# A ring of five for the transposed queries and keys, and the gates spread over twenty positions: one block of a mLSTM cross-attention and a feed-forward net

## The chip, the core and the metric

The kernel runs on one core of a Trainium2 chip. The metric is the device time of one execution in microseconds (us); the times of several executions and a profile of one are given. A core has TensorE (matmuls, called PE in the profile, with its weight loads as PEld), VectorE (DVE), ScalarE (ACT), GpSimd (POOL) and SyncE (SP, which here issues every DMA). Each engine works through its own instructions in order, and semaphores tie them together.

## The reference

Two parts follow each other, each with a residual. `B` is 8, `S` is 1024, the width is 512, with 8 heads of 64.

```python
# per sequence: q = layernorm(x), k = v = ctx
ig, fg = (concat(q, k, v) @ igate_w.T + igate_b).T, (... fgate ...).T
log_f = log_sigmoid(fg);  cs = cumsum(log_f)
log_D = where(tril, cs[:, :, None] - cs[:, None, :], -inf) + ig[:, None, :]
D = exp(log_D - max(log_D, -1))
C = (qh @ kh.T) / sqrt(64) * D
h = C / (maximum(abs(C.sum(-1)), exp(-max_log_D)) + 1e-6) @ vh
x = x + layernorm(h) * ln_scale

# feed-forward on all 8192 rows; weights are integers with a scale per 128 rows
h = layernorm(layernorm(x)) * gamma + beta
y = silu(h @ dequant(fc1_q, fc1_scales) + fc1_bias)
x = x + 0.5 * (y @ dequant(fc2_q, fc2_scales) + fc2_bias)
```

## The kernel before

The rows are cut into 64 chunks of 128 (`NS`). Four sequences run side by side (`SIDE`), so a group is four chunks, one of each sequence, and 16 groups (`NB`) pass; a state of each sequence is carried from chunk to chunk, so each chunk has a part inside (scores with a decay matrix) and a part from the state.

The order of the work is written out by hand. A slot `s` belongs to a chunk and has 16 positions (`POS`); every engine's program walks over slots and positions and does at each what is listed for it there. The FFN is a second stream through the same positions: 256 units (`NU`), 16 for each group of 512 rows, each unit 4 positions long and made of 128 of the 2048 hidden columns. `unit_at` says which unit is at a position; the first starts at position `LAGP`, so 84 positions after slot 0 began. At one position PE does two matmuls of the first layer (`fc1`, line 758; the activations are split in a high part `hhi` and a low part `hlo`) and three of the second for the unit three before (`fc2`, line 773). ScalarE and VectorE take turns in emptying the first layer's PSUM (lines 387, 396 and 620): PE's part `k` waits for the emptying of part `k - 2`. POOL adds the halves (line 318) and forms the low part of the result (line 308).

A chunk goes through these stages in slot `s` (and, as `b = s - 1`, in the slot after):

- normalised `x` and `ctx` are transposed on PE three slots ahead (lines 795 and 801) and copied into `qT` and `kT`, rings of four chunks (VectorE copies `kT`, line 647; ScalarE `qT`, line 406);
- in every fourth slot, the gate slot, the gates of the next four chunks are computed at positions 4 to 10: two sets of matmuls (lines 830 and 838), then on VectorE a logarithm by a series (`log_forget`, lines 533 to 552), two running scans (`running`, 554 to 563), and the operands of the exponent matrix (`sides`, 565 to 582), then exponents on ScalarE, three transposes and two small matmuls on PE (857 and 859), and the factors `fac` and `dec` (lines 715 to 717). They use `dmat` as room for their tables, so all of it lies between two uses of that buffer;
- state part (line 849, copied to `hint` at 447), exponents (868, then Relu and Exp at 465 and 468, masked by POOL at 343), scores (877), the product (VectorE, line 727), and `h` (811) in the slot after;
- `h` is divided by its normaliser, normalised, added to `x` and normalised twice more (lines 586 to 701); the result `hn` is transposed (884), copied to `hstage` (472), scaled by `gamma` and shifted by `beta` (415), and split into `hhi` (424) and `hlo` (653);
- the state is updated (820, 612), and `x` after the first part goes to a scratch tensor in DRAM and is loaded again at the end of the FFN unit that needs it.

All chunk stages share one pair of PSUM banks (`bank`), so each waits until the stage ahead of it has been emptied. The first FFN weights are loaded and converted from slot -3, three pieces a slot, the second from slot 3; they use `ybuf` and `rin`, which the FFN uses later. `load_in` brings one chunk at a time into `xin` and `cin`: it waits until the chunk ahead has been transposed.

## Time and profile before

| | |
|---|---|
| runs | 2075.92, 2074.83, 2075.59 us; median 2075.59 |
| the profiled execution | 2077.81 us, its span 2076.0 us |
| PE busy | 1845.7 us, 89% |
| VectorE / ScalarE / POOL busy | 69% / 53% / 57% |
| mean granted clock of PE | 0.928 |

The span reaches from the first to the last instruction of the profiled execution. A granted clock of 1.00 is full speed of PE, 0.5 half of it. An engine's busy share is a mean over stretches that differ, so the rows below look at single stretches: the timeline of one engine has start, duration, engine, line, operation, what it writes and reads, and in square brackets the idle time just before and what ended it.

### The profile page before, as it was taken

The numbers are of one execution on the slowest core, as the hardware profiler recorded it, in microseconds if no ns is written. First come the engines' busy times: TensorE is split into PE (matmuls) and PEld (weight loads), VectorE is DVE, ScalarE is ACT, GpSimd is POOL, SyncE is SP. The second block draws the span as 40 slices with busy tenths as digits, with TensorE's granted clock in tenths as the row PEclk, the third lists the DMA queues.
The fourth block names the chain that finished last, engine by engine and source line by source line (L and its number), as shares of the span: only waits on it lengthen the run. The fifth ranks groups of instructions, "written<-read, shape, count | busy, mean of one in ns | idle before, by whom it ended". The sixth has DMA issues, their size and how long they took to land.

```text
span 2076.0 us, 31561 instructions
## 1 busy us (share of the span) xinstructions
PE 1845.7 (89%) x10629; PEld 1413.2 (68%) x10629; DVE 1442.1 (69%) x2912; ACT 1108.4 (53%) x1868; POOL 1185.1 (57%) x1107
## 2 busy tenths in 40 slices
PE   3658889899898989989898998989899898999999
PEld 2546667677676767767676776767677676767777
DVE  3566677777776777777677777767767776776654
ACT  2334546455564645646464564646556464655654
POOL 0335757566564656646465665646566464655654
PEclk9676989899898989989899998989999898999999
DMA  4233222021121212112121211202121120212010
GB/s 130 69 109 104 65 81 72 26 92 52 46 72 49 85 36 92 52 46 72 42 91 36 92 51 47 72 28 89 52 89 49 51 72 26 92 42 71 27 66 21
DMA packets 100032, 132.75 MB, mean 64 GB/s; under 512 B 11440, under 2 KB 44272, under 8 KB 99872
## 3 DMA queue, kind: packets, MB, share of 16 engines
q1 hardware_dynamic: 99872, 130.73, 19.6%
q8 instruction: 86, 1.41, 0.3%
q14 instruction: 74, 0.61, 0.1%
HBM read 97.14 MB, written 33.55 MB: 63 GB/s over the span
## 4 chain that ended last, share of the span: by engine, by line
PE 65%; DVE 14%; POOL 5%; issue 5%; ACT 5%; DMA 2%; DVEq 2%; SPq 1%; POOLq 0%; ACTq 0%
PE zpsum L773 24%; PE ypsum L758 21%; PE bank L811 5%; PE bank L877 3%; DVE dmat L727 3%; PE bank L868 2%; PE bank L849 2%; PE bank L884 2%; POOL ybuf L318 2%; POOL ylo L308 2%; PE bank L801 1%; PE bank L820 1%; ACT vhalf L396 1%; PE bank L795 1%; PE bank L830 1%
## 5 line engine op out<-in xcount | busy, mean ns | idle before, releaser
L308 POOL TENSOR_TENSOR ylo<-ybuf,yhi 128x512 fp32r<-128x512 f32 x256 | 353.5, 1381 | 514.1 <-ACT yhi L401 514.1
L758 PE MATMUL ypsum<-hhi,w 128*128 128x512 f32 x1024 | 470.0, 459 | 69.1 <-DVE vhalf L620 58.4
L758 PE MATMUL ypsum<-hlo,w 128*128 128x512 f32 x1024 | 420.6, 411 | 0.0
L773 PE MATMUL zpsum<-w2h,yhi 128*128 128x512 f32 x1024 | 417.0, 407 | 0.7 <-POOL ylo L308 0.7
L773 PE MATMUL zpsum<-w2l,yhi 128*128 128x512 f32 x1024 | 417.1, 407 | 0.0
L773 PE MATMUL zpsum<-w2h,ylo 128*128 128x512 f32 x1024 | 414.6, 405 | 0.0
L318 POOL TENSOR_TENSOR ybuf<-ybuf,vhalf 128x512 f32<-128x512 f32 x256 | 328.8, 1284 | 110.3 <-DVE vhalf L620 110.3
L387 ACT ACTIVATE ybuf<-ypsum,b1c,s1c 128x512 f32<-128x512 f32 x256 | 199.1, 778 | 332.3 <-PE ypsum L758 201.2
L758 PEld LDWEIGHTS ypsum<-hhi,w 128*128 128x128 f32 x1024 | 201.9, 197 | 172.9 <-DVE vhalf L620 66.2
L626 DVE SCALAR_TENSOR_TENSOR ybuf<-tbuf,ybuf 128x512 f32<-128x512 f32 x256 | 205.3, 802 | 117.4 <-ACT tbuf L392 112.5
L620 DVE SCALAR_TENSOR_TENSOR ybuf<-ypsum,s1c,ybuf 128x512 f32<-128x512 f32 x256 | 191.5, 748 | 115.7 <-PE ypsum L758 77.8
L392 ACT ACTIVATE tbuf<-ybuf 128x512 f32<-128x512 f32 x256 | 159.8, 624 | 193.9 <-POOL ybuf L318 193.8
L773 PEld LDWEIGHTS zpsum<-w2h,yhi 128*128 128x128 f32 x1024 | 202.1, 197 | 48.2 <-issue 1.1
L773 PEld LDWEIGHTS zpsum<-w2l,yhi 128*128 128x128 f32 x1024 | 202.0, 197 | 47.8
L773 PEld LDWEIGHTS zpsum<-w2h,ylo 128*128 128x128 f32 x1024 | 201.6, 197 | 46.4
L758 PEld LDWEIGHTS ypsum<-hlo,w 128*128 128x128 f32 x1024 | 204.6, 200 | 22.7
L396 ACT ACTIVATE vhalf<-ypsum,s1c 128x512 f32<-128x512 f32 x256 | 173.4, 677 | 61.5 <-PE ypsum L758 61.5
L401 ACT ACTIVATE yhi<-ybuf 128x512 fp32r<-128x512 f32 x256 | 160.9, 628 | 80.3 <-DVE ybuf L626 80.2
L620 DVE SCALAR_TENSOR_TENSOR vhalf<-ypsum,s1c,vhalf 128x512 f32<-128x512 f32 x256 | 189.5, 740 | 12.0 <-PE ypsum L758 9.5
L811 PEld LDWEIGHTS bank<-vaug,dmat 128*128 128x128 f32 x1024 | 124.0, 192 | 6.0 <-ACT qT L406 1.3
L490 DVE TENSOR_SCALAR xin<-xin,xmv 128x512 f32<-128x512 f32 x64 | 48.8, 763 | 113.2 <-POOL xmv L300 113.2
L811 PE MATMUL bank<-vaug,dmat 128*128 128x65 f32 x1024 | 122.0, 272 | 0.5 <-ACT qT L406 0.5
(148 smaller groups left out, 2740.3 us busy)
## 6 DMA issues: line engine op xcount, KB each, us to landing
xin<-in_x_dram SPq DMA_DIRECT2D x64, 256.0 KB, 2.9
cin<-in_ctx_dram SPq DMA_DIRECT2D x64, 256.0 KB, 3.0
vaug<-in_ctx_dram SPq DMA_DIRECT2D x64, 256.0 KB, 3.3
hstage<-in_x_dram SPq DMA_DIRECT2D x64, 256.0 KB, 3.4
resid_scratch<-hx SPq DMA_DIRECT2D x64, 256.0 KB, 2.0
rin<-resid_scratch SPq DMA_DIRECT2D x64, 256.0 KB, 4.4
out_dram<-rin SPq DMA_DIRECT2D x64, 256.0 KB, 3.7
ybuf<-in_L_ffn_fc_q_dram SPq DMA_DIRECT2D x16, 256.0 KB, 3.7
```

What stands on the lines that cost most here:

```text
L308: pool.tensor_tensor(ylo[:, (u - 1) % YD, :], ybuf[:, (u - 1) % 2, :], yhi[:, (u - 1) % YD, :].bitcast(F32), ALU.subtract).then_inc(ylo_re ...
L318: pool.tensor_tensor(ybuf[:, u % 2, :], ybuf[:, u % 2, :], vhalf[:, :], ALU.add).then_inc(v_ready, 1)
L387: act.activation(ybuf[:, u % 2, :], ypsum[0][:, :], ACT.Identity, bias=b1c[:, j:j + 1], scale=s1c[:, j:j + 1]).then_inc(part_act, 1)
L392: act.activation(tbuf[:, :], ybuf[:, (u - 1) % 2, :], ACT.Tanh, scale=0.5).then_inc(pre_ready, 1)
L396: act.activation(vhalf[:, :], ypsum[0][:, :], ACT.Copy, scale=s1c[:, 2 * NJ + j:2 * NJ + j + 1]).then_inc(part_act, 1)
L401: act.activation(yhi[:, (u - 1) % YD, :], ybuf[:, (u - 1) % 2, :], ACT.Copy).then_inc(yhi_ready, 1)
L620: dve.scalar_tensor_tensor(out=acc, in0=ypsum[1][:, :], scalar=s1c[:, k * NJ + j:k * NJ + j + 1], in1=acc, op0=ALU.mult, op1=ALU.add).then ...
L626: dve.scalar_tensor_tensor(out=y, in0=tbuf[:, :], scalar=1.0, in1=y, op0=ALU.add, op1=ALU.mult).then_inc(y_ready, 1)
L727: dve.tensor_tensor(dv, dv, bank[:, :, :], ALU.mult).then_inc(s_["scored"], 1)
L758: last = pe.matmul(ypsum[k % 2][:, :], w1[:, k, j * P:(j + 1) * P], ht[:, n % 2, k, :], start=ht is hhi, stop=ht is hlo)
L773: last = pe.matmul(zpsum[m][:, :], yt[:, u % YD, ms], wt[:, j, :], start=(j == 0 and t == 0), stop=(j == NJ - 1 and t == 2))
L811: last = pe.matmul(bank[:, e, pr * VW:(pr + 1) * VW], dmat[:, e, pr, :], vaug[:, pr, e * VW:(e + 1) * VW], start=True, stop=True)
```

## The change

Nothing of the computation changes. The parts are:

- every chunk stage has, for each of the four chunks of a group (`k` = 0 to 3), its own slot offset and position (`STAGE`, `due`); `qT` and `kT` are rings of five chunks, so a chunk can be transposed one slot earlier, and the fourth chunk's exponents are computed at the end of the slot ahead;
- the gates of a group are computed in the last slot of the group ahead, in steps of one or two VectorE operations at positions 3 to 14, and end at positions 1, 6 and 7 of the slot after. They have tables of their own (`gates`, which lie under `rside`). The values leave PSUM through ScalarE with the bias and the first Abs and Relu in one operation;
- the first five chunks are loaded at the start, into room that `hhi` and `hlo` will use later, and so are the first pieces of both FFN weights; the second weights are converted from slot -1;
- `beta` is multiplied with the first FFN weights once, and added to the first bias; the transposed `hn` is scaled straight out of PSUM into `hhi` and `hlo`, in four pieces each, and `hstage` falls away;
- `kT` is copied, and `hn` formed, on ScalarE; the residual is formed in `xres`, which is loaded at position 11 and stored from position 9;
- the FFN starts at position 88; two warming matmuls in place of one stand at each position ahead of it, from slot -1.

```diff
-LAGP = 84
+RING = 5
+EARLY = 5
+STAGE = {
+    "T": ((-4, 0), (-4, 1), (-4, 0), (-5, 14)),
+    "arg": ((0, 9), (0, 8), (0, 7), (-1, 15)),
+    "exp": ((0, 10), (0, 9), (0, 8), (0, 0)),
+    "mask": ((0, 11), (0, 10), (0, 9), (0, 1)),
+    "inter": ((0, 6), (0, 6), (0, 5), (0, 6)),
+    "hint": ((0, 7), (0, 7), (0, 6), (0, 7)),
+    "score": ((0, 11), (0, 10), (0, 9), (0, 8)),
+    "weigh": ((0, 12), (0, 11), (0, 10), (0, 9)),
+    "h": ((0, 14), (0, 13), (0, 12), (0, 12)),
+    "hout": ((0, 15), (0, 14), (0, 13), (0, 13)),
+    "kg": ((1, 3), (1, 2), (1, 4), (1, 2)),
+    "upd": ((1, 4), (1, 3), (1, 5), (1, 3)),
+    "state": ((1, 5), (1, 4), (1, 6), (1, 4)),
+    "hT": ((2, 1), (2, 3), (2, 1), (2, 2)),
+    "hhi": ((2, 2), (2, 4), (2, 2), (2, 3)),
+    "hlo": ((2, 3), (2, 5), (2, 3), (2, 4)),
+}
+LAGP = 88
 YD = 3
 
...
+        def due(stage, s, pos):
+            for k, (off, p) in enumerate(STAGE[stage]):
+                if p == pos and (s - off) % SIDE == k and is_chunk(s - off):
+                    return s - off
+            return -1
...
+        def gates_for(s):
+            return (s + 1) // SIDE if s % SIDE == SIDE - 1 and is_chunk(s + 1) else -1
...
+            for t in range(EARLY):
+                sp.dma_start(x_of(t), xf[rows(t), :]).then_inc(l_ex[t], 16)
+                sp.dma_start(c_of(t), cf[rows(t), :]).then_inc(l_ec[t], 16)
...
+            for i in range(KT):
+                load_w1(i)
+            load_w2(0)
+            sp.dma_start(lnsc[:, :], ln_scale.rearrange("(o d) -> o d", o=1).broadcast_to([P, D])).then_inc(l_const, 16)
+            sp.dma_start(b2h[:, :], b2.rearrange("(o d) -> o d", o=1).broadcast_to([P, D])).then_inc(l_const, 16)
+            load_w2(1)
...
+                    if pos == 2 and is_chunk(s + 5) and s + 5 >= EARLY:
+                        t = s + 5
+                        wait(sp, s_["qT_psum"], t if t > EARLY else 1)
+                        sp.dma_start(xin[:, :], xf[rows(t), :]).then_inc(l_x, 16)
+                        wait(sp, s_["kT_psum"], t if t > EARLY else 1)
+                        sp.dma_start(cin[:, :], cf[rows(t), :]).then_inc(l_ctx, 16)
...
+                    if pos == 9 and is_chunk(b):
+                        wait(sp, s_["r_ready"], s)
+                        sp.dma_start(resid[rows(b), :], xres[:, :]).then_inc(st_r, 16)
+                    if pos == 11 and is_chunk(s):
+                        wait(sp, st_r, 16 * s)
+                        sp.dma_start(xres[:, :], xf[rows(s), :]).then_inc(l_xr, 16)
...
+                    c = due("exp", s, pos)
+                    if c >= 0:
+                        wait(act, s_["arg_psum"], c + 1)
+                        wait(act, s_["h_psum"], c)
+                        wait(act, s_["g_base"], c // SIDE + 1)
+                        act.activation(dmat[:, :, :, :].rearrange("p e r t -> p e (r t)"), bank[:, :, :], ACT.Relu,
+                                       scale=-1.0).then_inc(s_["d_raw"], 1)
+                        act.wait_ge(s_["d_raw"], c + 1)
+                        act.activation(dmat[:, :, :, :], dmat[:, :, :, :], ACT.Exp, scale=-1.0).then_inc(s_["d_exp"], 1)
+                    t = due("T", s, pos)
+                    if t >= 0:
+                        wait(act, s_["kT_psum"], t + 1)
+                        act.activation(kT[:, :, t % RING, :], bankB.rearrange("p (k t) -> p k t", t=P), ACT.Copy
+                                       ).then_inc(s_["kT_ready"], 1)
                         wait(act, s_["qT_psum"], t + 1)
-                        act.activation(qT[:, :, t % SIDE, :], bankA.rearrange("p (k t) -> p k t", t=P), ACT.Copy
+                        act.activation(qT[:, :, t % RING, :], bankA.rearrange("p (k t) -> p k t", t=P), ACT.Copy
                                        ).then_inc(s_["qT_ready"], 1)
...
+                    c = due("hhi", s, pos)
+                    if c >= 0:
+                        k, hb = c % SIDE, c // SIDE
+                        wait(act, s_["hT_psum"], c + 1)
+                        if c == 0:
+                            act.wait_ge(l_bias, 48)
                         if k == 0:
                             wait(act, fc1_part, 4 * NJ * (hb - 1))
+                        for kt in range(KT):
+                            last = act.activation(hhi[:, hb % 2, kt, k * P:(k + 1) * P], bankA[:, kt * P:(kt + 1) * P],
+                                                  ACT.Copy, scale=gcol[:, kt:kt + 1])
+                        last.then_inc(hhi_ready, 1)
...
+                    if pos == 2 and gates_for(s) >= 0:
+                        n = gates_for(s)
+                        wait(act, s_["g_psum2"], n + 1)
+                        if n == 0:
+                            act.wait_ge(c_bias, 1)
+                        act.activation(g_e, bankA[:, 0:P], ACT.Abs, bias=bcol3[:, 1:2])
+                        act.activation(g_r, bankA[:, 0:P], ACT.Relu, bias=bcol3[:, 2:3], scale=-1.0)
+                        act.activation(g_i, bankA[:, P:2 * P], ACT.Identity, bias=bcol3[:, 0:1]
+                                       ).then_inc(s_["g_evac"], 1)
+                        act.wait_ge(s_["g_evac"], n + 1)
                         act.activation(g_e, g_e, ACT.Exp, scale=-1.0).then_inc(s_["g_exp"], 1)
+                    if pos == 7 and is_chunk(b):
+                        wait(act, s_["r_coef"], s)
+                        wait(act, s_["x1_ready"], s)
+                        wait(act, s_["upd_psum"], n_upd[s])
+                        act.activation(hn[:, :], hx[:, :], ACT.Identity, bias=omv[:, 8:9], scale=omv[:, 5:6]
+                                       ).then_inc(s_["hn_ready"], 1)
+                        act.activation(xres[:, :], hx[:, :], ACT.Identity, bias=omv[:, 7:8], scale=omv[:, 6:7]
+                                       ).then_inc(s_["r_a"], 1)
...
+                    c = due("hlo", s, pos)
+                    if c >= 0:
+                        k, hb = c % SIDE, c // SIDE
+                        wait(dve, hhi_ready, c + 1)
+                        if c == SIDE:
+                            dve.wait_ge(w_lo, NJ)
+                        for kt in range(KT):
+                            ks = slice(k * P, (k + 1) * P)
+                            last = dve.scalar_tensor_tensor(out=hlo[:, hb % 2, kt, ks], in0=bankA[:, kt * P:(kt + 1) * P],
+                                                            scalar=gcol[:, kt:kt + 1],
+                                                            in1=hhi[:, hb % 2, kt, ks].bitcast(F32),
+                                                            op0=ALU.mult, op1=ALU.subtract)
+                        last.then_inc(hlo_ready, 1)
...
+                    if pos == 3 and n >= 0:
+                        wait(dve, s_["g_exp"], n + 1)
+                        dve.tensor_scalar(g_a, g_e, 2.0, None, ALU.add)
+                        dve.drain()
+                        dve.reciprocal(g_z2, g_a)
+                    if pos == 4 and n >= 0:
+                        dve.drain()
+                        dve.tensor_tensor(g_z, g_e, g_z2, ALU.mult)
+                        dve.drain()
+                        dve.tensor_tensor(g_z2, g_z, g_z, ALU.mult)
+                    if pos == 5 and n >= 0:
+                        dve.drain()
+                        dve.tensor_scalar(g_a, g_z2, ATANH[3], None, ALU.mult)
+                        dve.drain()
+                        dve.scalar_tensor_tensor(out=g_a, in0=g_a, scalar=ATANH[2], in1=g_z2, op0=ALU.add, op1=ALU.mult)
...
+                    if pos == 8 and n >= 0:
+                        dve.drain()
+                        low = negc[:, 0:1].broadcast_to([P, P])
+                        dve.tensor_tensor_scan(g_cs, g_lf, low, 0.0, ALU.add, ALU.max)
+                        dve.drain()
+                        dve.tensor_tensor(g_i, g_i, g_cs, ALU.subtract)
+                    if pos == 9 and n >= 0:
+                        dve.drain()
+                        low = negc[:, 0:1].broadcast_to([P, P])
+                        dve.tensor_tensor_scan(g_m, g_i, low, NEG if chunk_of(SIDE * n) == 0 else mu[:, n % 2:n % 2 + 1],
+                                               ALU.max, ALU.max)
+                        dve.drain()
+                        dve.tensor_scalar(nme[:, :], g_m[:, P - 1:P], -1.0, None, ALU.mult)
+                        dve.tensor_tensor(mu[:, (n + 1) % 2:(n + 1) % 2 + 1], g_m[:, P - 1:P], g_cs[:, P - 1:P], ALU.add)
+                        dve.drain().then_inc(s_["g_max"], 1)
+                    if pos == 11 and n >= 0:
+                        dve.tensor_scalar(g_x, g_m, m_m, None, ALU.mult)
+                        dve.drain()
+                        dve.scalar_tensor_tensor(out=g_x, in0=g_i, scalar=m_a, in1=g_x, op0=ALU.mult, op1=ALU.add)
+                    if pos == 12 and n >= 0:
+                        dve.drain()
+                        dve.tensor_copy(g_hi.bitcast(F32R), g_x)
+                        dve.drain()
+                        dve.scalar_tensor_tensor(out=g_x.bitcast(F32R), in0=g_hi, scalar=m_loneg, in1=g_x,
+                                                 op0=ALU.mult, op1=ALU.add)
+                    if pos == 13 and n >= 0:
+                        dve.drain()
+                        wait(dve, s_["arg_psum"], SIDE * n)
+                        dve.tensor_scalar(lside[:, :], g_x, m_a, m_m, ALU.mult, ALU.add)
+                    if pos == 14 and n >= 0:
                         wait(dve, s_["g_fdone"], 3 * n + 1)
                         wait(dve, s_["g_tpsum"], n)
-                        dve.tensor_scalar(fl[:, :, :], mask16[:, :, :], egate[0][:, P - 1:P], None, ALU.mult
+                        dve.tensor_scalar(fl[:, :, :], mask16[:, :, :], e_mu[:, P - 1:P], None, ALU.mult
                                           ).then_inc(s_["g_fl"], 1)
-                    if pos == 10 and is_gate(s):
-                        wait(dve, s_["g_tpsum"], n + 1)
+                    if pos == 1 and s % SIDE == 0 and is_chunk(s):
+                        wait(dve, s_["h_psum"], s)
+                        dve.drain()
+                        dve.tensor_scalar(g_base, g_x, m_mneg, m_a, ALU.mult, ALU.add)
...
+                    if pos == 7 and is_gate(s):
+                        dve.tensor_tensor(rside[:, :, :], g_base.unsqueeze(1).broadcast_to([P, NH, P]),
+                                          delta[:, :].unsqueeze(2).broadcast_to([P, NH, P]), ALU.mult)
+                        dve.drain().then_inc(s_["g_base"], 1)
+                    if pos == 9 and s == -3:
+                        gate_bias()
+                        shift_halves()
+                    if pos == 9 and s == 3:
+                        shift_bias()
...
+                        for _ in range(2):
+                            pe.matmul(zpsum[0][:, 0:P], ident[:, :], ident[:, :], start=True, stop=True)
...
+                    if pos == 5 and s == 3:
+                        pe.wait_ge(w_one, NJ)
+                        pe.wait_ge(c_bhl, 1)
+                        for k in range(KT):
+                            for j in range(NJ):
+                                x0 = 2 * (k * NJ + j)
+                                last = pe.matmul(ypsum[1][:, x0:x0 + 2], w1[:, k, j * P:(j + 1) * P], bhl[:, k, :],
                                                  start=True, stop=True)
```

## Rows read from the trace of the kernel before

**Rows 1.** The chain of work that ended last, by engine, from the page:

```profile
PE 65%; DVE 14%; POOL 5%; issue 5%; ACT 5%; DMA 2%; DVEq 2%; SPq 1%; POOLq 0%; ACTq 0%
```

**Rows 2.** Stretches: length, busy us (instructions) by engine, granted clock, DMA share, GB/s:

```profile
65.95:85.73 19.78, 13.34 (x95) 11.72 (x95) 9.29 (x24) 5.80 (x9) 7.16 (x8) 0.74 0.32 107
163.29:194.06 30.77, 25.90 (x121) 18.52 (x121) 19.23 (x37) 16.91 (x30) 17.72 (x17) 0.66 0.27 87
226.72:259.46 32.74, 26.94 (x160) 20.18 (x158) 22.40 (x40) 18.14 (x32) 23.20 (x21) 1.00 0.27 89
302.53:1887.76 1585.23, 1461.52 (x8562) 1118.48 (x8561) 1158.27 (x2331) 882.51 (x1493) 947.68 (x883) 0.94 0.19 61
669.76:696.64 26.88, 25.90 (x159) 20.34 (x158) 21.57 (x41) 16.46 (x29) 19.11 (x18) 1.00 0.29 91
696.64:722.92 26.28, 25.92 (x159) 20.34 (x158) 19.26 (x37) 16.45 (x29) 17.86 (x17) 1.00 0.26 89
749.22:790.96 41.74, 34.64 (x196) 25.28 (x195) 29.40 (x65) 18.62 (x36) 18.48 (x19) 0.84 0.10 32
```

**Rows 3.** PE's timeline in the gate slot from 1113 us:

```profile
1117.81 1.07 PE L830 MATMUL bank<-qT,wg 128*32 128x512 f32 x8
...
1119.66 0.50 PE L758 MATMUL ypsum<-hhi,w 128*128 128x512 f32 x1
...
1122.16 0.40 PE L773 MATMUL zpsum<-w2h,yhi 128*128 128x512 f32 x1
1122.40 0.40 PE L773 MATMUL zpsum<-w2l,yhi 128*128 128x512 f32 x1
...
1130.40 0.80 PE L758 MATMUL ypsum<-hhi,w 128*128 128x512 f32 x1 [4.05 <-DVE vhalf L620]
...
1131.42 0.63 PE L773 MATMUL zpsum<-w2h,yhi 128*128 128x512 f32 x1
1131.85 0.63 PE L773 MATMUL zpsum<-w2l,yhi 128*128 128x512 f32 x1
...
1139.09 0.61 PE L859 MATMUL bank<-fl,sel 128*128 128x16 f32 x2 [4.07 <-DVE fl L706]
```

**Rows 4.** VectorE's timeline in the same slot:

```profile
1124.20 0.97 DVE L534 TENSOR_SCALAR dmat<-dmat 128x128 f32<-128x128 f32 x1 [0.26 <-ACT dmat L443]
...
1128.79 0.29 DVE L550 SCALAR_TENSOR_TENSOR dmat<-dmat 128x128 f32<-128x128 f32 x1
...
1131.37 0.61 DVE L555 TENSOR_TENSOR_SCAN dmat<-dmat,negc 128x128 f32<-128x128 f32 x1
...
1135.35 0.34 DVE L578 TENSOR_SCALAR lside<-dmat,cmask 128x128 fp32r<-128x128 f32 x1
```

**Rows 5.** The chain in order of time (start, us, what):

```profile
196.36 5.33 DMA rin<-in_L_ffn_fc_scales_dram
```

**Rows 6.** First gate matmul; then line 758: ns min/median/max, first and last start:

```profile
39.69 1.94 PE L830 MATMUL bank<-qT,wg 128*32 128x512 f32 x8 [0.79 <-ACT qT L406]
...
L758 PE MATMUL ypsum<-hhi,w x1024: 387/428/796, 166.3 to 2062.2; 128*128 128x512 f32 x171
```

**Rows 7.** Lines 534 and 595 on VectorE, ns min/median/max:

```profile
L534 DVE TENSOR_SCALAR dmat<-dmat x16: 214/971/972, 46.3 to 1856.9; 128x128 f32<-128x128 f32 x16
...
L595 DVE SCALAR_TENSOR_TENSOR nrm<-nrm x64: 154/874/1005, 68.7 to 1966.8; 128x8 f32<-128x8 f32 x64
```

**Rows 8.** Groups by line: busy us, mean ns of one, idle before:

```profile
L459 ACT ACTIVATE hx<-hx,omv 128x512 f32<-128x512 f32 x64 | 51.9, 811 | 13.9 <-DVE hn L701 13.5 <-issue 0.3
...
L647 DVE COPY kT<-bank 128x512 f32<-128x512 f32 x64 | 44.2, 691 | 96.3 <-PE bank L795 96.2
...
L406 ACT ACTIVATE qT<-bank 128x512 f32<-128x512 f32 x64 | 38.2, 597 | 60.2 <-PE bank L801 60.2
...
L701 DVE TENSOR_SCALAR hn<-hx,omv 128x512 f32<-128x512 f32 x64 | 35.4, 552 | 0.0
...
L331 POOL TENSOR_TENSOR w2l<-rin,w2h 128x512 fp32r<-128x512 f32 x16 | 22.2, 1386 | 1.5 <-ACT w2h L433 1.5
```

730 lines of the change are left out of this document (345 added, 385 removed).

## The prediction, made before the changed kernel was run

> **What bounds the kernel now.** I began with the chain of work that ended last: PE holds 65% of the span of 2076.0 us, VectorE 14%, POOL and ScalarE 5% each [rows 1]. PE sets the end, so the question is what keeps it from being busy at full clock. Then I cut the span into stretches [rows 2]. From 302.53 to 1887.76 us lie 13 equal groups of four slots, 1585.23 / 13 = 121.9 us each. Three slots of a group take 26.88, 26.28 and again 26.28 us, 79.4 together, with PE busy for 25.9 of each at a granted clock of 1.00. The fourth, the gate slot, takes 121.9 - 79.4 = 42.5 us on average; the one shown has a clock of 0.84. One more gate slot lies ahead of that stretch, so there are 14 under the FFN. A gate slot costs 42.5 - 26.3 = 16.2 us more than a plain one; 14 of them make 227 us.
>
> PE's timeline of one gate slot [rows 3] shows where these go. PE stands for 4.05 us before an FFN matmul that waits for VectorE's part addition, and for 4.07 us before the small matmul that waits for `fl`. After each stop the FFN matmuls start 0.43 us apart instead of 0.24 (1.2 against 2.4 GHz). VectorE's timeline [rows 4] shows the reason: steps 6 to 8 of the gates run there without a break, and the part addition, `x1` statistics and `fl` queue behind them.
>
> Split of the 16.2: waiting 4.05 + 4.07 = 8.1; gate matmuls 1119.66 - 1117.81 = 1.85 for the first set, and by an estimate from it some 1.5 for the second set, the transposes and `fl`, 3.4 in all; the rest, 4.7, is the low clock (some 23 matmuls x 0.2).
>
> Ahead of the groups the chain runs through DMA loads of the second FFN weights, one of 5.33 us in the slot shown [rows 5]. The three slots from 163.29 to 259.46 take 96.2 us where three plain ones take 79.4 [rows 2]. The first FFN matmul starts at 166.3 [rows 6].
>
> **The change, part by part.**
>
> Gates in single steps. This removes the 8.1 of waiting and the 4.7 of clock, 12.8 a group, if nothing takes their place; the 3.4 of matmuls stay (the ring of five cuts most of the first gate matmuls in two, with the same columns). What takes their place is VectorE's load. In a plain slot it is busy 19.2 us [rows 2]. The gate arithmetic, without PSUM evacuation (now ScalarE's), `g_base`, `fac` and `rside` (in the slot after), is the run from 1124.20 to 1129.08 and that from 1131.37 to 1135.69 less `g_base` (0.34), about 8.8 us [rows 4]. Off VectorE go the `kT` copy (0.69) and `hn` (0.55) [rows 8]; `hlo` in four pieces adds about 0.4. That makes 19.2 + 8.8 - 1.2 + 0.4 = 27.2 us. PE has in this slot 26.3 + 2.7 of gate matmuls - 1.5 for the transposes and exponents that moved to the neighbours, 27.5. So the two are level, and any stretching of VectorE's steps is a stall of PE.
>
> They will be stretched. The same `tensor_scalar` takes 214 ns at least and 971 ns in the middle: long where a POOL operation is under way, short where POOL is idle. `nrm` goes from 154 to 874 ns in the same way [rows 7]. Until now the gate chain ran while POOL stood still, waiting for VectorE. POOL is busy 17.9 us of a plain slot [rows 2], 0.65 of 27.5. I let each of the 11 steps meet a POOL operation with that chance and then wait half of the difference of 0.75: 11 x 0.65 x 0.375 = 2.7 us. VectorE then needs 29.9, 2.4 more than PE. Bounds: 0 (steps fall into POOL's pauses) and 0.75 (971 - 214 ns) at each of the 19 operations wider than a column, 14.3.
>
> The Trainium skill says this as a rule (SBUF — State Buffer, Who interferes with whom): VectorE in its two-port modes, or with two SBUF inputs, and GpSimd take one pair of ports as an exclusive lock, and whoever comes second stands until the first has finished. By that, with every step colliding, the sum gets the upper bound; the trace agrees where it has such pairs.
>
> New order of the chunk stages. `hn` and the residual (0.81 each on ScalarE [rows 8]) now stand one behind the other ahead of the copy of `hint` in three slots of four, and the exponent's Relu comes behind two FFN operations (each about 0.6, as the `qT` copy) where the scores are due one position later. Worked along the queues: about 1.3 us where PE's `arg` waits for `hint`, 0.6 where `score` waits for Relu, 2 us a group; bounds 0 and 5, since plain slots leave VectorE 7 us and ScalarE 10 [rows 2]. On SP the store at position 9 waits for POOL's `r_ready`, and behind it stand the load of `xres` and the output stores; `xres` is used seven positions after its load's turn, over 11 of a slot's 26 us, so I let this cost nothing; uncovered it would be a load of some 3 to 5 us a slot.
>
> So 2.4 + 2.0 = 4.4 us a group come back, and 12.8 - 4.4 = 8.4 go: 14 x 8.4 = 118 us. A group should take 113.5.
>
> Shift in the first bias. ScalarE loses the copy to `hstage` and the conversion to `hhi`, each of the size of the `qT` copy (0.60), keeps four scalings, and gets the `kT` copy, again 0.60 [rows 8]. The 0.6 saved is worth nothing, because ScalarE is busy only 16.5 us of 26.3; without that cover it would be 0.6 a slot. The price is 64 small matmuls and a few VectorE operations once, in slot 3, before the FFN. By the nearest row with full-size weights one FFN matmul starts every 0.24 us at 512 columns [rows 3]; these have two columns, so 64 of them cost from 0 to 15 us, double at the low clock. I take half of that, 7. Slot 3 waits for VectorE's gates too, so half of it is hidden.
>
> First chunks at once. Before, each of four loads waits for the transposes of the chunk ahead, and the first gate matmul starts at 39.69 [rows 6]. Afterwards the chain of one chunk is statistics, POOL's power and normalisation, about 3 us, but VectorE also waits for four constants of which SP issues two last, behind 34 other loads; so the first gate matmul at about 30 instead of 39.7: 9 us gained (0 to 14).
>
> Second weights early. They begin four slots sooner and have their own buffers, so by the FFN all are there: 96.2 - 79.4 = 16.8 us gained. Their conversion (the POOL part 1.39 [rows 8], three a slot) now lengthens slots -1 to 4, by an estimate half of 3 x 0.8 us each in the chain of one chunk: -7. The transposed `h` leaves that chain (weighing goes straight to the `h` matmuls), by an estimate 2.5 a slot (two copies of 0.6 and their matmuls) in five slots: +12. The second half of the shift work: -4. The FFN starts at position 88 instead of 84: -5, of which 2 come back as chunk work done earlier. The gates in slot 3 instead of 4 are equal in length; the pairs of warming matmuls, some 7 us of PE a slot, are hidden, as PE is busy 13.3 of 19.8 there [rows 2]; uncovered they cost up to 20. Early gain 9 - 7 + 12 - 4 - 5 + 2 = 7, with bounds of -13 and 22.
>
> **Sum.** The profiled run took 2077.8 us, 1.8 beyond its span: 2077.8 - 118 - 16.8 - 7 = 1936. The median of the runs is 2.2 lower, so I forecast 1934.
>
> **The rivals.**
>
> Steps free. VectorE's pauses take the steps in and about 1 us a group comes back: 14 x 11.8 = 165; 2075.6 - 165 - 23.8 = 1887. For it: 7 us of slack a plain slot. Against it: the gate slot itself has none.
>
> Stalls at many places. If 10 us a group return (longer queues on ScalarE and POOL, not only the collisions), 14 x 2.8 = 39: 2075.6 - 39 - 23.8 = 2013. For it: every stage has moved a position or two nearer to its user.
>
> No change in the groups: the wait only moves, 14 to 15 us return, and the result is within 0.2% of the old time, about 2075. Against it: two waits of 4 us become many of under 1 us, and the clock should stay up.
>
> Slower: the collisions with POOL decide. In the gate slot all 19 gate operations wait the full 0.75: 14.3 on VectorE, 14 beyond PE, with the 2 of the other slots 16 a group. Then a group loses 16 - 12.8 = 3.2: 2075.6 + 45 - 23.8 = 2097. It decides from 12.8 + 23.8 / 14 = 14.5 us a group on. The Trainium skill's rule named above (SBUF — State Buffer, Who interferes with whom), taken in full, ends here. For the case: 971 ns is the median [rows 7]. Against it: of two operations in a step the second starts when POOL has just been let in or held, and POOL waits for VectorE when VectorE is late.
>
> Slower by the clock. If many short waits held the clock at 1.2 GHz through the gate slot, 80 matmuls x 0.2 = 16 us a group would come back beside the 4.4: 2075.6 + 14 x 7.6 - 23.8 = 2158. The rows speak against it: from 226.72 to 259.46 PE was idle for 5.8 of 32.7 us and the clock was 1.00 [rows 2].
>
> **How the numbers follow.** Likeliest case 0.55, its own range 1892 to 1976 (its 4.4 between 1.4 and 7.4); steps free 0.24; many stalls 0.12; no change 0.03; slower 0.06 (collisions 0.04, clock 0.02). Faster by over 0.2%, about the smallest difference that can be told from none here, 0.91; within it 0.03; slower 0.06. The range goes from the case of free steps with the best start, 1887 - 15 = 1872, to that of many stalls with a start 7 us worse, 2020.
>
> **What would show it.** Right: groups of 111 to 116 us, the gate slot near 31, granted clock near 1.00, no PE wait above 2 us, VectorE near full from positions 3 to 13 of every fourth slot; slots without waits for weight loads; first FFN matmul between 145 and 175. Wrong: a mean clock still below 0.95, waits of PE for VectorE of 3 us and more, short gate operations with means of 0.8 us, or an FFN start after 185.

## The result, and the profile after

The changed kernel takes 2178.86 us (median; 2177.93 to 2179.39) against 2075.76 of the kernel before on the same chip: a ratio of 1.0496, 95% interval 1.0478 to 1.0514. It is 5% slower, where 1934 us was forecast, and outside the range. The profiled run took 2178.88 us with a span of 2177.2.

The windows of the changed kernel, with the columns of [rows 2]: the 13 groups of four slots, then the four stretches of one group from `h` matmul to `h` matmul, the gate slot last.

```profile
386.93:2052.29 1665.36, 1444.48 (x8580) 1103.42 (x8579) 1166.49 (x2328) 871.20 (x1492) 961.40 (x874) 0.97 0.18 57
386.93:421.97 35.04, 29.57 (x177) 22.85 (x176) 26.65 (x54) 18.73 (x33) 21.62 (x19) 1.00 0.14 45
421.97:450.63 28.66, 24.87 (x154) 19.42 (x153) 18.10 (x39) 15.21 (x27) 18.10 (x17) 1.00 0.25 83
450.63:479.83 29.20, 26.46 (x156) 20.76 (x155) 21.00 (x42) 15.62 (x27) 17.64 (x16) 0.94 0.21 72
479.83:516.85 37.02, 31.75 (x191) 23.13 (x192) 25.16 (x51) 18.03 (x32) 18.24 (x17) 0.91 0.13 38
```

A group takes 1665.36 / 13 = 128.1 us instead of 121.9: 6.2 more, where 8.4 less was forecast. PE is busy for 111.1 us of it (112.4 before) and idle for 17.0 (9.5 before). The clock rose from 0.94 to 0.97, and the gate slot shown takes 37.0 where 41.7 were read. The other three stretches can't be set beside plain slots one by one: the `h` matmul now stands at positions 14, 13, 12 and 12 of its slot, so they hold 18, 15 and 15 positions (36, 30 and 30 matmuls of line 863, where every slot of [rows 2] under the FFN has 32 of line 758). Together they are the 48 positions of three slots, and take 35.04 + 28.66 + 29.20 = 92.9 us where 79.4 were read: time left the gate slot and came back, with interest, in the others.

The chain of work that ended last, by engine, shows the same beside [rows 1]: no engine sets the end alone any more.

```profile
PE 29%; DVE 22%; POOL 19%; issue 14%; ACT 8%; DVEq 6%; DMA 1%; SPq 1%; POOLq 0%; ACTq 0%
```

PE's waits in the 13 groups, after (line waiting, releaser: us in all, times, longest). L959 is the update matmul, L984 the intermediate matmul, L863 the first FFN matmul, L946 the transposes of `hn`, L921 the gates, L1002 the argument, L1017 the scores. "issue" is a wait for which the view names no releaser; DVEq is VectorE's queue, here the drains behind `fac` (L823) and `rside` (L827):

```profile
PE bank L959 <- POOL hn L401: 78.7, 45, 2.4
PE bank L984 <- DVE state L709: 30.9, 14, 3.0
PE ypsum L863 <- DVE vhalf L639: 26.9, 20, 2.2
PE bank L946 <- issue: 13.0, 12, 1.1
PE bank L921 <- ACT dmat L482: 13.0, 12, 1.1
PE bank L1002 <- issue: 9.7, 22, 0.9
PE bank L1002 <- DVEq L827: 8.9, 12, 1.4
PE ypsum L863 <- DVE ybuf L639: 8.0, 18, 2.0
PE bank L1017 <- ACT dmat L482: 6.4, 15, 1.0
PE bank L946 <- ACT gates L525: 6.3, 12, 0.6
PE bank L984 <- DVEq L823: 5.2, 10, 0.6
```

Of before, the same view of 13 groups has three ([rows 3] shows one of each of the first two; the third waits for the weighing):

```profile
PE ypsum L758 <- DVE vhalf L620: 52.1, 21, 4.7
PE bank L859 <- DVE fl L706: 49.3, 13, 4.1
PE bank L884 <- DVE dmat L727: 22.2, 39, 1.0
```

The waits for `fl` and for the weighing are gone or small; of those for the part addition 26.9 + 8.0 = 34.9 us are left, none above 2.2. In their place stand many short ones, and the largest sum, 78.7 us, is one that the forecast never mentions: the update waits for `kg`, POOL's product of values and factors (line 401).

One such stop, on POOL and then on PE:

```profile
460.30 1.27 POOL L377 TENSOR_TENSOR ylo<-ybuf,yhi 128x512 fp32r<-128x512 f32 x1 [1.80 <-ACT yhi L474]
461.53 1.50 POOL L401 TENSOR_TENSOR hn<-vaug,fac 128x512 f32<-128x512 f32 x1
```

```profile
463.17 1.14 PE L959 MATMUL bank<-vaug,hn 128*64 128x65 f32 x16 [2.34 <-POOL hn L401]
...
464.83 0.63 PE L863 MATMUL ypsum<-hlo,w 128*128 128x512 f32 x1
465.26 0.63 PE L878 MATMUL zpsum<-w2h,yhi 128*128 128x512 f32 x1
```

POOL starts `kg` the moment it has finished `ylo`, with no idle time of its own; and `ylo` came late because it waits for ScalarE. PE meets the update one position after the position where `kg` is issued, and stands 2.34 us. Behind it the FFN matmuls start 0.43 us apart instead of 0.24 (1.2 against 2.4 GHz): this stop took the clock with it. Most stops at the update did not. A stop of the same length in another slot, and the stop for `state` in the gate slot:

```profile
402.75 0.69 PE L959 MATMUL bank<-vaug,hn 128*64 128x65 f32 x16 [2.35 <-POOL hn L401]
...
403.70 0.40 PE L863 MATMUL ypsum<-hlo,w 128*128 128x512 f32 x1
403.94 0.39 PE L878 MATMUL zpsum<-w2h,yhi 128*128 128x512 f32 x1
```

```profile
504.87 1.97 PE L984 MATMUL bank<-state,qT 64*128 64x65 f32 x16 [2.95 <-DVE state L709]
...
507.37 0.63 PE L863 MATMUL ypsum<-hlo,w 128*128 128x512 f32 x1
507.80 0.63 PE L878 MATMUL zpsum<-w2h,yhi 128*128 128x512 f32 x1
```

In the 13 groups PE stands ten times for `state` for 2.94 to 2.96 us, and each time the matmuls behind start 0.43 us apart. Of 23 stops of 2.34 to 2.38 us at the update six are followed by that at once and two within four matmuls, of 11 stops of 1.84 or 1.85 us none.

### The profile page after: what moved, and what is told of

Same layout as the page of the kernel before. It is cut to its first block, busy times and chain, and to the rows that moved or that the text cites. A ratio compares the mean times of both kernels' runs of the same rounds, so it can differ in the third digit from the quotient of the medians.

```text
span 2177.2 us, 32494 instructions
## 1 busy us (share of the span) xinstructions
PE 1869.1 (86%) x11117; PEld 1443.2 (66%) x11117; DVE 1462.5 (67%) x2949; ACT 1101.0 (51%) x1884; POOL 1205.1 (55%) x1107
## 4 chain that ended last, share of the span: by engine, by line
PE 29%; DVE 22%; POOL 19%; issue 14%; ACT 8%; DVEq 6%; DMA 1%; SPq 1%; POOLq 0%; ACTq 0%
PE ypsum L863 9%; PE zpsum L878 7%; POOL ybuf L388 6%; POOL ylo L377 5%; PE bank L1026 3%; ACT dmat L482 2%; PE bank L984 2%; DVEq L556 2%; DVE vhalf L639 2%; PE bank L1017 2%; DVEq L827 2%; POOL hx L384 2%; ACT yhi L474 2%; DVE hlo L695 2%; POOL dmat L432 2%
## 5 line engine op out<-in xcount | busy, mean ns | idle before, releaser
L377 POOL TENSOR_TENSOR ylo<-ybuf,yhi 128x512 fp32r<-128x512 f32 x256 | 329.3, 1286 | 537.3 <-ACT yhi L474 537.3
L863 PE MATMUL ypsum<-hhi,w 128*128 128x512 f32 x1024 | 462.1, 451 | 39.6 <-DVE vhalf L639 29.9
L388 POOL TENSOR_TENSOR ybuf<-ybuf,vhalf 128x512 f32<-128x512 f32 x256 | 339.1, 1325 | 134.0 <-DVE vhalf L639 134.0
L863 PE MATMUL ypsum<-hlo,w 128*128 128x512 f32 x1024 | 412.7, 403 | 0.0
L878 PE MATMUL zpsum<-w2l,yhi 128*128 128x512 f32 x1024 | 410.8, 401 | 0.0
L878 PE MATMUL zpsum<-w2h,ylo 128*128 128x512 f32 x1024 | 408.5, 399 | 0.0
L863 PEld LDWEIGHTS ypsum<-hhi,w 128*128 128x128 f32 x1024 | 198.3, 194 | 135.6 <-DVE vhalf L639 38.1
L652 DVE SCALAR_TENSOR_TENSOR ybuf<-ytanh,ybuf 128x512 f32<-128x512 f32 x256 | 190.5, 744 | 40.6 <-ACT ytanh L465 37.9
L465 ACT ACTIVATE ytanh<-ybuf 128x512 f32<-128x512 f32 x256 | 160.8, 628 | 108.5 <-POOL ybuf L388 107.8
L863 PEld LDWEIGHTS ypsum<-hlo,w 128*128 128x128 f32 x1024 | 199.9, 195 | 23.0
L384 POOL TENSOR_TENSOR hx<-hx,nrm 128x512 f32<-128x512 f32 x64 | 68.6, 1072 | 142.3 <-DVE nrm L682 142.3
L661 DVE TENSOR_TENSOR dmat<-dmat,bank 128x1024 f32<-128x1024 f32 x64 | 77.9, 1218 | 98.9 <-POOL dmat L432 77.5
```

Of the source, the lines that this page charges most:

```text
L377: pool.tensor_tensor(ylo[:, (u - 1) % YD, :], ybuf[:, (u - 1) % 2, :], yhi[:, (u - 1) % YD, :].bitcast(F32), ALU.subtract).then_inc(ylo_re ...
L384: pool.tensor_tensor(hv4, hv4, nrm[:, 1, :].rearrange("p (e r) -> p r e", e=2).unsqueeze(3) .broadcast_to([P, PR, 2, DH]), ALU.mult).then_ ...
L388: pool.tensor_tensor(ybuf[:, u % 2, :], ybuf[:, u % 2, :], vhalf[:, :], ALU.add).then_inc(v_ready, 1)
L465: act.activation(ytanh[:, (u - 1) % YD, :], ybuf[:, (u - 1) % 2, :], ACT.Tanh, scale=0.5).then_inc(pre_ready, 1)
L652: dve.scalar_tensor_tensor(out=y, in0=ytanh[:, (u - 1) % YD, :], scalar=1.0, in1=y, op0=ALU.add, op1=ALU.mult).then_inc(y_ready, 1)
L863: last = pe.matmul(ypsum[k % 2][:, :], w1[:, k, j * P:(j + 1) * P], ht[:, n % 2, k, :], start=ht is hhi, stop=ht is hlo)
```

## The experiments

Three theories were put against each other. **Q**: stages of one chunk now stand at successive positions, `kg` above all behind POOL's FFN work, and whichever is late stops PE. **B**: `kg` shares the buffer of `hn` and waits for its transposes. **V**: VectorE's gate steps, with POOL's collisions, are the cause. Each ratio is to the kernel before on the same chip, whose median went from 2074.35 to 2077.65 us from chip to chip; differences in us between two runs are good to some 3 us. An edit that adds lines shifts the line numbers (L959 is L961 in the first run).

**`kg` in a buffer of its own**, in three slots of four.

```diff
-kg = hn ... wait(pool, hT_psum, c)
+kg_of(c) = dmat[:, 1] (c % 4 != 2) ... wait(pool, h_psum, c + 1)
```

> Only the place of the product `kg` (values times factors, on POOL) changes: in three slots of four it is written into the unused half of `dmat` instead of `hn`, so it no longer has to wait for the transposes of `hn`; its position and its place in POOL's queue stay. Theory B (shared buffer: `kg` waits until PE has transposed `hn`): the waits of the update matmul (78.7 us in 45 updates of the changed kernel) go in the three slots, some 5.5 us a group, 14 x 5.5 = 77: about 2100 us. Theory Q (POOL's queue: `kg` stands behind the difference `ylo`, which itself waits for ScalarE): nothing changes, 2170 to 2185 us, and the update matmul still waits 1.8 to 2.4 us each time. Theory V (VectorE's gate steps set the time): also nothing.

Measured 2176.72 us (ratio 1.0476, 1.046 to 1.0492). The update waits as before:

```profile
PE bank L961 <- POOL dmat L403: 74.5, 34, 2.4
```

B is out.

**`kg` first in its slot.**

```diff
-"kg": ((1, 3), (1, 2), (1, 4), (1, 2)),
+"kg": ((1, 0), (1, 0), (1, 4), (1, 0)),   # and the own buffer
```

> The same own place for `kg`, and in the three slots `kg` is issued at position 0 of the slot, ahead of POOL's `ylo` and `v` addition, instead of positions 2 or 3; the update matmul stays where it was. Theory Q (POOL's queue): the update's waits in these slots go, 78.7 / 13 = 6.1 us a group less what the gate slot keeps (0.4), so 14 x 5.5 = 77 less: about 2100 us (2085 to 2115). Theory B expects the same here and tells itself apart in the run before. Theory V (VectorE's gate steps): PE stands elsewhere instead, 2160 to 2180 us.

Measured 2141.88 us (1.0311, 1.0295 to 1.0326): 37 less, not 77, between what Q and V gave. PE's waits of that run, from 380 to 2020 us:

```profile
PE bank L986 <- DVE state L711: 48.3, 20, 3.1
PE ypsum L865 <- DVE vhalf L641: 35.5, 43, 2.3
...
PE bank L970 <- DVE state L711: 12.7, 10, 1.6
...
PE bank L961 <- POOL hn L403: 4.2, 11, 0.4
```

The update's wait has gone in these slots (4.2 us are left, in the gate slot). Some 30 of its 74 us are back one link later, where the intermediate matmul (17 more than in the changed kernel) and the gate transposes (L970, new in the list) wait for `state`, and 9 at the part addition.

**Without the logarithm steps.** Positions 3 to 7 of VectorE's gates run for the first group alone.

```diff
-if pos == 4 and n >= 0:      # so at 3 to 7
+if pos == 4 and n == 0:
```

> Left out for all groups but the first: the ten VectorE operations of positions 3 to 7 that turn the forget gate into its logarithm (the scans and all later steps still run, on other numbers). Theory V (VectorE in the gate slot): the gate slot falls from 37 to about 31 us as forecast, 14 x 6 = 84 less, about 2095 us. Theory Q (POOL's queue before the update): only the waits in the gate slot shrink (of the intermediate matmul for `state`, 30.9 / 13 = 2.4 us a group, and part of those for the part addition, 2.1), at most 14 x 3.5 = 49 less: 2130 to 2150 us; the update's 78.7 us of waits stay.

Measured 2142.18 us (1.0304, 1.0261 to 1.0348): 37 less, 2.6 a group. The rows say which part of it is V's:

```profile
PE bank L960 <- POOL hn L401: 78.2, 45, 2.4
PE ypsum L864 <- DVE vhalf L639: 28.3, 21, 2.3
PE bank L985 <- DVE state L709: 14.9, 12, 1.6
```

Half of the wait for `state` goes; the update's stays whole, and so do the waits for `vhalf`. V holds a part of the loss, about as much as `kg` first gave back, and none of what stands at the update.

**`hint` ahead of `hn` on ScalarE.**

```diff
+c = due("hint", s, pos): copy of bank to hint
 if pos == 7 and is_chunk(b): hn, then the residual
-c = due("hint", s, pos): copy of bank to hint
```

> One move on ScalarE: the copy of `hint` goes ahead of `hn` and the residual where they stand at the same position. My forecast let this order cost 1.3 us a group. If so, 14 x 1.3 = 18 less, about 2160 us, and the issue wait of the argument matmul (9.7 us in 13 groups) goes. If the order on ScalarE costs nothing, 2174 to 2184 us. If `hn` is then late for the residual and the store, slower by some us.

Measured 2173.38 us (1.0463, 1.0447 to 1.0478), some 5 us less and hardly to be told from none, where 18 were expected if the order cost what the forecast said. The wait named "issue" at the argument matmul fell from 9.7 to 3.3 us in the 13 groups, half a us a group.

**`kg` late in the kernel before.** The one part of the change that Q names, alone:

```diff
-if pos == 15 and is_chunk(s) ...: kg of chunk s
+if pos == 3 and is_chunk(b) ...: kg of chunk b = s - 1, behind ylo and the v addition
```

> One part of the change alone, in the kernel before: POOL's `kg` goes from position 15 of its slot to position 3 of the next, behind `ylo` and the `v` addition, with the update matmul still at position 4. Nothing else moves; the gates stay in their three blocks. Theory Q (`kg` close to its user behind POOL's FFN operations): PE waits at the update as in the changed kernel, 1.7 to 2.2 us in each of 56 slots, about 110 us more: 2140 to 2230 us. Theory V (only VectorE's gate steps matter): the wait is covered, 2070 to 2095 us.

Measured 2324.91 us against 2074.35: 1.1205, 1.1182 to 1.1228, 251 us slower. PE's waits from 380 to 2200, and one plain slot of 31.12 us where [rows 2] has 26.28:

```profile
PE bank L820 <- POOL hn L324: 150.3, 46, 3.4
PE ypsum L758 <- DVE vhalf L620: 51.5, 18, 4.7
PE bank L859 <- DVE fl L706: 48.7, 13, 4.1
```

```profile
775.46:806.58 31.12, 27.47 (x159) 21.60 (x158) 19.17 (x37) 16.57 (x29) 17.87 (x17) 0.95 0.22 75
```

PE waits 3.3 us at each update, in slots that were full at a clock of 1.00; the slot loses 4.8, as PE's busy time grows by 1.5 at the lower clock. That is more than Q expected (waits of 1.7 to 2.2 us, at most 2230 us). Nothing of VectorE was touched, and the waits for `vhalf` and `fl` are what they were. Q's mechanism alone makes a kernel slower by far more than the whole change did.

**The whole chain earlier.** `kg` at position 0 in all four slots (in the gate slot in `cin`, whose load moves to position 6), the update and `state` a position earlier.

```diff
-"upd": ((1, 4), (1, 3), (1, 5), (1, 3)),  "state": ((1, 5), (1, 4), (1, 6), (1, 4)),
+"upd": ((1, 3), (1, 2), (1, 4), (1, 2)),  "state": ((1, 4), (1, 3), (1, 5), (1, 3)),
```

> The whole chain made earlier: `kg` at position 0 in all four slots (in the gate slot it is written into `cin`, whose next load moves to position 6), the update matmul one position earlier in each slot and `state` with it (two positions earlier than `kg` allowed so far in no slot). In the run with `kg` alone at position 0 PE's waits moved to the users of `state`: 4.03 us a group at the intermediate matmul and 1.06 at the gate transposes. Theory Q in its wider form (the stages `kg`, update, `state`, intermediate stand at successive positions, and whichever is late next stops PE): some 4 of these 5.1 us go, 14 x 4 = 56 less than the 2142 of that run: about 2086 (2070 to 2105). Theory V (VectorE's queue in the gate slot makes `state` late wherever it stands): the gate slot keeps its 2.5, only the other slots gain, 14 x 2.2 = 31 less: 2105 to 2120.

Measured 2123.52 us (1.0225, 1.0202 to 1.0248): 55 less than the changed kernel, but only 18 less than the run with `kg` first, where Q expected 56 and V 31; it lies above both ranges. The next links in line:

```profile
PE ypsum L869 <- DVE vhalf L645: 39.7, 44, 2.3
PE bank L990 <- DVEq L829: 28.3, 12, 2.5
```

Of the 61 us of waits for `state` in the run with `kg` first 48 went, but the intermediate matmul now waits 28.3 us for `fac` (L829), a wait of 5.2 us in the changed kernel and 6.4 in that run, and the other waits grew as well.

**Two short waits more.** The chain early, `hint` ahead of `hn`, and:

```diff
-"hT": ((2, 1), (2, 3), (2, 1), (2, 2)),   # hhi and hlo follow
+"hT": ((2, 1), (2, 3), (2, 1), (2, 3)),
```

> As the run before, and two more moves: ScalarE's copy of `hint` ahead of `hn`, and the transposes of `hn` for the fourth chunk of a group one position later (with `hhi` and `hlo`), where PE stands 1.09 us a group for the copy of the transposed q. If each short wait is a price of its own, 14 x (1.1 + 0.4) = 21 less than the run before. If PE only stands at the next stage instead, the same within 6 us.

Measured 2130.55 us (1.027, 1.0253 to 1.0287): no gain, 7 us worse. The 13 us that the transposes stood for "issue" are gone; the intermediate matmul waits 21 us for their `hlo` instead, where it was 3.5.

**The gates' links set apart**, with the chain early.

```diff
-if pos == 5 and is_gate(s): gate transposes;  6: fac;  7: rside
+if pos == 4 and is_gate(s): gate transposes;  5: fac;  6: rside
-if pos == 13 and n >= 0: lside;  14: fl
+if pos == 1 and is_gate(s): fl;  2: lside
```

> The run with the whole chain early (2124 us), and two links of the gates set apart: the gate transposes at position 4 of the slot after the gates with `fac` at 5 and `rside` at 6 (PE stood 2.30 us a group for `fac`), and `fl` and `lside` moved from the gate slot's positions 13 and 14 to positions 1 and 2 of the next slot (PE stood 1.39 us a group for the part addition queued behind them). If each wait has its own price: 14 x 3.7 = 52 less, about 2072 us, level with the kernel before. If the next stage is late in its place, as in the run that moved `hint` and the transposes: 2100 to 2125 us.

Measured 2089.12 us (1.0071, 1.005 to 1.0091): 34 of the 52. `fl` and `lside` leave VectorE's gate slot here, so a part of the 34 may be V's.

**The same without the logarithm steps**, with the diff of the earlier run without them.

> The run with the gates apart (2089 us), and left out: the ten VectorE steps of the forget gate's logarithm for all groups but the first. There PE still stands 4.9 us a group for VectorE (part additions 2.4, `state` 2.4). Theory V for what is left (VectorE's gate steps): 14 x 4 = 56 less, about 2033 us. If these waits come from the stages' own distances: at most 15 less, 2074 to 2087. In the changed kernel as it is the same cut gave 37 us.

Measured 2075.47 us (0.9993, 0.9982 to 1.0004): 14 less, so V held about 1 us a group of what was left there.

**Four further versions.** All with the gates apart and early loads of the sixth chunk: `state` of the gate slot earlier and one set of transposes later; the same without the transposes; and two built on the first, in which a late stage and its user move together (fourth chunk; second chunk too). The expectations stand in this order.

```diff
-"upd": (..., (1, 4), ...), "state": (..., (1, 5), ...)      # third chunk
+"upd": (..., (1, 2), ...), "state": (..., (1, 3), ...)
-"hT": (..., (2, 1), ...)                                    # third chunk, not in the second version
+"hT": (..., (2, 2), ...)
-"inter": (0, 6), "hint": (0, 7), "score": (0, 8), "weigh": (0, 9)     # fourth chunk, third version
+"inter": (0, 7), "hint": (0, 8), "score": (0, 9), "weigh": (0, 10)
-"inter" 6, "hint" 7, "arg" 8, "exp" 9, "mask" 10, "score" 10, "weigh" 11, "hT" of the fourth 2
+"inter" 7, "hint" 8, "arg" 9, "exp" 10, "mask" 11, "score" 11, "weigh" 12, "hT" of the fourth 3   # fourth version
```

> The run with the gates apart (2089 us), the early loads of the sixth chunk (4.4 us gained alone), the update and `state` of the gate slot at positions 2 and 3 (PE stood 1.06 us a group for this `state`), and the transposes of `hn` in the slot after the gates one position later (PE stood 1.45 us there for ScalarE's copy of the transposed q). Each wait at its own price: 4 + 14 x 2.5 = 39 less, about 2050 us, below the kernel before. If the next stage is late in its place: 2075 to 2087.

> As the first run of this call, but the transposes of `hn` stay where they were: early loads, and update and `state` of the gate slot at positions 2 and 3. Each wait at its own price: 4 + 14 x 1.06 = 19 less than 2089, about 2070 us. If the intermediate matmul then waits elsewhere: 2080 to 2087. The difference to the first run prices the place of the transposes alone (20 us if their wait has its own price, 0 if the queue behind takes it).

> The version level with the kernel before (2076 us), and for the fourth chunk of a group the intermediate matmul, `hint`, the scores and the weighing each one position later: PE stood 1.71 us a group in the gate slot for `hlo`, which stands one position ahead of the intermediate matmul. Each wait at its own price: 14 x 1.7 = 24 less, about 2052 us, faster than the kernel before. If the next stage takes it over: 2068 to 2078.

> As the run before, and the same room for the second chunk: the transposes of `hn` that PE does in the slot's position 2 go to 3 (1.08 us of waits a group), the second chunk's intermediate matmul, `hint`, argument, exponent, mask, scores and weighing go one position later (0.72 us of waits at the argument). Own prices: 14 x 1.8 = 25 less than the run before, about 2027 us. If the next stage takes it over, the same within 6 us.

Measured 2076.12 (1.0003, 0.9991 to 1.0015), 2085.64 (1.004, 1.0029 to 1.0051), 2076.31 (0.9997, 0.9982 to 1.0012) and 2077.81 us (1.0003, 0.9994 to 1.0013). The first is level with the kernel before, 103 us under the changed one; the place of the transposes alone, the first against the second, is worth 9.5 of the 20 that were expected. After that each wait taken away is back at the next link: the first and the last of these runs from 380 to 2020 us,

```profile
PE bank L988 <- DVE hlo L701: 22.4, 12, 1.9
PE ypsum L867 <- DVE vhalf L645: 18.8, 19, 2.2
...
PE ypsum L867 <- DVE ybuf L645: 15.2, 33, 2.1
```

```profile
PE ypsum L867 <- DVE vhalf L645: 28.9, 30, 2.5
PE ypsum L867 <- DVE ybuf L645: 24.2, 37, 1.6
...
PE bank L988 <- DVE hlo L701: 8.3, 23, 0.7
```

where `hlo` gives up 14 us and the part additions take 19. No version here beats both kernels.

**Ahead of the FFN**, three runs on the changed kernel: without the warming matmuls, without the shift in the first bias, and with the sixth chunk's loads early.

```diff
-elif u < 0 and s >= -1: two matmuls of ident by ident
```

```diff
-if pos == 5 and s == 3: 64 matmuls of w1 by bhl
-if pos == 9 and s == 3: shift_bias()
```

```diff
-if pos == 2 and is_chunk(s + 5) and s + 5 >= EARLY: t = s + 5
+t = EARLY if s == -2 else s + 5    # slot 0 skipped
```

> Left out: the pairs of warming matmuls on the identity (they give no result) in the slots ahead of the FFN. The forecast called them hidden, and up to 20 us if not. In the changed kernel PE is busy 30.4 us of the 32.0 from 108 to 140, 10.7 of it with these pairs. Theory P (in these slots PE itself sets the pace, which is why the FFN starts at 180 and not by 160): the FFN starts 10 to 25 us earlier and the time falls as much, 2155 to 2170. Rival (the chain of one chunk sets it): start at 178 to 181, time 2175 to 2182; with a colder clock at the start even a few us more.

> Left out: the 64 small matmuls of w1 by the shift and VectorE's steps that add them to the first bias (the shift is missing in the output). They take PE 11.1 us from 122; the forecast charged 7 and 4 us more for VectorE's half of it, half hidden. If they stand on the chain that sets the FFN's start: start at 167 to 172 instead of 180, time 2166 to 2172. If they are covered by the chunk stages' waits: start at 178 or later, 2175 to 2181.

> The loads of the sixth chunk's x and ctx move on SP from slot 0 to slot -2, ahead of the waits for weight conversions. VectorE stands 5.16 us for this x at 57. If that wait is on the chain of the first slots: the FFN starts 3 to 5 us earlier, 2172 to 2176 us. If not (the slots ahead of the FFN are set elsewhere): 2177 to 2181.

Measured 2187.37 (1.0541, 1.0525 to 1.0557), 2172.05 (1.047, 1.0455 to 1.0486) and 2174.43 us (1.0485, 1.047 to 1.0501). The first FFN matmul (its start is the figure ahead of "to") of the changed kernel, without warming and without shift; with early loads it starts at 176.7:

```profile
L863 PE MATMUL ypsum<-hhi,w x1024: 387/426/797, 180.1 to 2162.5; 128*128 128x512 f32 x171
```

```profile
L863 PE MATMUL ypsum<-hhi,w x1024: 386/402/796, 189.1 to 2170.5; 128*128 128x512 f32 x171
```

```profile
L863 PE MATMUL ypsum<-hhi,w x1024: 387/414/797, 170.8 to 2156.0; 128*128 128x512 f32 x171
```

The shift costs 9.3 us at the start and 7 in the total, the late load 3.4 at the start and some 4 in the total (2 by the ratios, whose intervals overlap). The warming pairs pay: with them the window from 140 to 180 us has a clock of 0.87; without them it has 0.50, the FFN starts 9 us later and the kernel takes 8.5 us more. First without, then with them:

```profile
140.00:180.00 40.00, 26.40 (x148) 23.29 (x149) 20.21 (x52) 8.53 (x17) 12.17 (x13) 0.50 0.17 53
```

```profile
140.00:180.00 40.00, 30.96 (x256) 27.98 (x256) 25.31 (x70) 11.32 (x23) 15.79 (x17) 0.87 0.16 53
```

## Why the prediction was wrong

**The step that failed** is "New order of the chunk stages", put at 2 us a group with bounds 0 and 5. I worked along ScalarE's queue alone and took the slack of a plain slot (VectorE 7 us, ScalarE 10) as cover. But these links between engines were not covered by the average idle time of an engine; what counted is how far a link's issue stands ahead of its user, and the forecast put the move of `kg` at nothing without a word. Before, `kg` stood five positions ahead of the update; afterwards one, behind `ylo` and, at position 3, the `v` addition.

In numbers of a group, from the rows of waits (each divided by 13): the terms that I had came out near their size, but two of three by luck. `arg` waits (9.7 + 8.9) / 13 = 1.4 where 1.3 were charged for `hint`; only the 9.7, 0.7 a group, is of that kind (it is what `hint` ahead of `hn` cut), and the 8.9 is a wait for `rside` that I did not have. Part additions behind VectorE take (26.9 + 8.0) / 13 = 2.7 for 2.4; but 18.9 us of them stand at one place, position 0 of the slot after the gates, behind `lside` and `fl`, and stayed when the ten logarithm steps were left out (all of L863's waits for `vhalf` fell from 39.7 to 18.1 us in the run that moved these two steps away). So they come from two stretched steps in the wrong place and not from the load of VectorE's whole slot, from which I had them. Scores are 0.5 for 0.6. The ones I had not, beside `rside`: update 6.1, intermediate for `state` and `fac` 2.8, transposes of `hn` 1.5, gates behind the exponent 1.0, together 11.4. PE's idle time was to be 9.5 - 8.1 + 4.4 = 5.8 and is 17.0, which is 11.2 more. That its place in POOL's queue makes the wait for `kg` is shown by three runs: the buffer alone changed nothing, `kg` first took the wait away, `kg` late in the kernel before brought it there. That the distances of the links hold most of what was lost is shown by the moved versions, which left out no gate step and won 103 us back: 37 with `kg`, 18 with the update and `state`, 34 with the gates' links (a part of which may be V's) and 13 in the last step, some 4 of these by the early loads. VectorE's ten logarithm steps held 37 us ahead of those moves and 14 after most of them. Where the rest would have to come from stays open: each link in the last versions that I set apart handed its wait to another.

**Gates in single steps.** The 8.1 of waiting did go. Of the 4.7 of low clock only 1.3 did (PE's busy time, 112.4 to 111.1): the clock of the groups is 0.97, not 1.00. FFN matmuls that start some 0.43 us after the one ahead, with no wait between, fell from 231 to 132 in the 13 groups: 76 of these stand behind the stops for `state` and 34 behind those at the update. This is the other 3.4 of the miss: 11.2 + 3.4 = 14.6 a group, 204 us over 14 groups of the 245 by which the forecast missed. Of the other 41 some 30 lie ahead of the groups: the FFN starts 13.8 us later and its first 64 positions take 7.2 less, 6.6 lost where 23.8 were to be gained. The last 11 I have not placed.

**Collisions with POOL.** Right in kind, too small inside VectorE: 2.7 us of stretching were allowed. Three of the 19 steps (ns min/median/max):

```profile
L770 DVE SCALAR_TENSOR_TENSOR gates<-gates x16: 291/1190/1410, 42.9 to 1925.4; 128x128 f32<-128x128 f32 x16
L803 DVE TENSOR_SCALAR lside<-gates,cmask x16: 347/1127/1131, 49.2 to 1939.6; 128x128 fp32r<-128x128 f32 x16
L807 DVE TENSOR_SCALAR fl<-mask,gates x16: 229/1252/1257, 49.5 to 1940.7; 128x16 f32<-128x16 f32 x16
```

These three lose 2.7 us between minimum and median, all 19 together 7.2, half of the bound of 14.3. Line 770 takes 0.29 us in the two cases without a POOL operation beside it and 1.18 to 1.41 in the 14 with one. By the Trainium skill (SBUF — State Buffer, Who interferes with whom) a VectorE operation that needs the port pair it shares with GpSimd stands until GpSimd's is done, where GpSimd was first. The trace agrees for these, and has others, as the reciprocal (0.95 us in all 16), that never stretch. VectorE still is busy only 25.2 us of the gate slot's 37.0, and leaving out ten of its steps gave 37 us, so the slower-by-collisions rival did not decide.

**The start.** The first gate matmul came at 31.82, as forecast, but the first FFN matmul at 180.1, after the 145 to 175 named. The shift took PE 11.1 us by the trace, within its bounds of 0 and 15; the sum charged 4 for it after hiding half (the expectation above misstates this as 7 and 4), and 7 was measured. From the first gate matmul to the first `h` matmul the kernel now takes 36.1 us (31.82 to 67.89) instead of 26.3 (39.69 to 65.95), but over 30 positions instead of 14, as the gates start a slot earlier. From there to the first FFN matmul it takes 112.2 us for 74 positions, before 100.4 for 66: 1.52 us a position in both, and 1.39 without the shift's 9.3 us. The shift and the sixth chunk's load, held on SP behind the waits for weights, are 9.3 and 3.4 of the late start. What the weight conversions cost there was not tried. With the second weights early the first 64 positions of the FFN take 132.0 us (180.06 to 312.09) instead of 139.2 (166.30 to 305.47): 7 net of the 16.8, in slots that carry the new waits.

**The rivals.** "Stalls at many places" had the mechanism, queues on ScalarE and POOL; its 10 us a group were too few (4.4 + 14.6 = 19.0 came back), and 0.12 too little a chance. Neither of the two slower rivals happened. A slower case of this kind, one stage put one position ahead of its user, was missing.

## What to carry to other kernels

When stages of a hand-ordered pipeline move, write down for each link (producer's position, what is queued ahead of it on its engine, user's position) how many positions lie between, before and after; a link cut to one position behind another engine's in-order work was a stop of PE here in most slots, and in every slot of the kernel before with `kg` late. Average slack of an engine did not pay for it. And price a wait in a slot that runs at full clock above its length: here 3.3 us of waiting cost a slot 4.8.
